# Edge counting in a graph kernel: four unread products after each window, and the input's second load in the fifth block

**Profile.** The page is one execution under the profiler, slowest core; times in us unless marked ns, Lnnn a source line. Parts: engine busy times, 40 slices in busy tenths (PEclk is TensorE's granted clock), DMA queues, the critical chain, the costliest instruction groups (busy, mean ns, idle before and its releaser), DMA issues. The chain is left out here.

```text
span 2556.6 us, 48463 instructions
## 1 busy us (share of the span) xinstructions
PE 1833.1 (72%) x13986; PEld 1430.8 (56%) x13986; DVE 1553.9 (61%) x4128; ACT 880.7 (34%) x1637; POOL 924.7 (36%) x1183
## 2 busy tenths in 40 slices
PE   1677777777999999986952856666566666665488
PEld 0233344445999999983632644444444444444377
DVE  7866877665644444447454866666666666666743
ACT  4388557666111111112120333333333333333420
POOL 3221222111200000000014777777777777777100
PEclk9998999978999999997976555555555555555699
DMA  4411111111000000090012222222222222222200
GB/s 140 129 54 49 44 50 61 63 60 50 2 2 2 2 2 2 2 340 2 1 35 34 66 60 58 59 59 58 60 58 59 59 58 60 59 58 53 71 2 20
DMA packets 87660, 134.25 MB, mean 53 GB/s; under 512 B 48866, under 2 KB 56674, under 8 KB 87480
## 3 DMA queue, kind: packets, MB, share of 16 engines
q1 hardware_dynamic: 41416, 84.79, 9.8%
q0 software_dynamic: 25344, 38.98, 7.6%
q10 hardware_dynamic: 20720, 8.06, 1.4%
HBM read 97.15 MB, written 34.58 MB: 52 GB/s over the span
## 5 line engine op out<-in xcount | busy, mean ns | idle before, releaser
L1504 POOL DMA_INDIRECT counts<-p_rows,rows x784 | 744.8, 950 | 302.8 <-issue 238.6
L1733 PE MATMUL ps_e_z<-e_w_q,counts 128*128 128x96 f32 x1568 | 362.5, 426 | 88.7 <-issue 84.7
L1733 PEld LDWEIGHTS ps_e_z<-e_w_q,counts 128*128 128x128 f32 x1568 | 341.8, 330 | 123.0 <-issue 115.5
L599 DVE TENSOR_TENSOR hot_w<-iota_w,places_now 128x1600 f16<-128x1600 f16 x300 | 297.0, 990 | 161.6 <-PE ps_counts L625 132.0
L625 PE MATMUL ps_counts<-hot_w,hot_p 128*128 x1196 | 285.0, 369 | 119.3 <-DVE hot_p L599 73.5
L1744 PE MATMUL ps_e_seg<-counts 128*128 128x192 f16 x784 | 140.4, 358 | 276.8 <-DVE counts L1561 276.8
L1744 PEld LDWEIGHTS ps_e_seg<-counts 128*128 128x128 f16 x784 | 100.5, 137 | 362.1 <-DVE counts L1544 341.6
L1681 ACT ACTIVATE counts<-ps_e_z 128x768 f16<-128x768 f32 x98 | 79.5, 811 | 625.9 <-DVE ps_e_z L1550 621.0
L1550 DVE TENSOR_TENSOR ps_e_z<-ps_e_z,counts 128x768 f32<-128x768 f32 x98 | 94.7, 967 | 310.0 <-DMA counts<-p_rows,rows 294.5
L566 POOL TENSOR_TENSOR places_now<-places,origins (+1 forms) x302 | 114.9, 381 | 433.8 <-DVE hot_p L599 306.3
L987 PE MATMUL ps_hop<-y_even,counts 128*128 128x192 f16 (+1 forms) x3125 | 264.8, 247 | 7.6 <-DVE y_even L841 6.9
(11 more groups left out here) (407 smaller groups left out, 2500.0 us busy)
## 6 DMA issues: line engine op xcount, KB each, us to landing
counts<-count_rows SPq DMA_DIRECT2D x30, 800.0 KB, 6.7
count_rows<-staged SPq DMA_DIRECT2D x25, 800.0 KB, 3.8
counts<-p_rows,rows POOLq DMA_INDIRECT x784
e_attr<-attr_parts SPq DMA_DIRECT2D x99, 72.0 KB
attr<-attr_parts SPq DMA_DIRECT2D x50, 140.6 KB
e_dst_rows<-dst_row SPq DMA_DIRECT2D x99, 64.0 KB
e_w_q<-q_rows ACTq DMA_DIRECT2D x392, 12.0 KB
attr_parts<-staged SPq DMA_DIRECT2D x6, 784.0 KB, 14.7
```

Source lines behind the costliest of these rows:

```text
L599: made = nc.vector.tensor_tensor(hot[:, s, :, :].rearrange("p j (e t) -> p j e t", t=2), iota_w[:, 0:n].rearrange("p (e t) -> p e t", t=2) ...
L1504: nc.gpsimd.indirect_dma_start(z[:, slot, j, :], None, k.p_rows, bass.IndirectOffsetOnAxis(rows, 0)) \
L1733: mm = pe.matmul(ps_z[:, two, j // (STEP_TILES // 2), at:at + D], u_hot[:, two, j * P:(j + 1) * P], w_q[:, fed, j // Q_TILES, :], start=Tr ...
```

**Old kernel.**

| | before |
|---|---|
| median of 3 runs | 2563.97 us (2559.85 to 2564.96) |
| the profiled execution | 2558.31 us |
| its span | 2556.6 us |
| mean granted TensorE clock | 0.757 |
| TensorE busy | 1833.1 us (72%) |
| VectorE busy | 1553.9 us (61%) |
| ScalarE busy | 880.7 us (34%) |

**Task.**

```python
edge_index = jnp.stack([src, dst])
h = jnp.maximum(_layernorm(x, axis=-1), 0.0)
x = x + _L0_gnn_ref(h, edge_index)            # ten times: out = spmm(out) * BETA + h * ALPHA
h = jnp.maximum(_layernorm(x, axis=-1), 0.0)
x = x + _L1_gnn_ref(h, src, dst, L1_gnn_W, L1_gnn_b)
h = jnp.maximum(_layernorm(x, axis=-1), 0.0)
x = x + _L2_gnn_ref(h, edge_index, edge_attr_4, ...)
h = jnp.maximum(_layernorm(x, axis=-1), 0.0)
x = x + _L3_gnn_ref(h, edge_index, L3_gnn_W1, ...)
```

**Modification.** Behind the closing product of each window stand four more products, of 112 columns each, into the 112 unused columns of the bank that was just opened. Nothing reads them. The load of `x` no longer stands before the first block; it is issued in the fifth block, after that block's attribute loads and before its store.

```diff
@@ count_edges, SyncE, one_block @@
                         sp.wait_ge(u_done, n)
                     load(n)
 
+                if isinstance(d, int) and d == 4:
+                    load_x(sp, k, k.x, x_in)
+                    sp.dma_start(k.x[LAST:P, NB - 1, :], k.named["x"][0:P - LAST, :]).then_inc(x_in, 16)
                 sp.wait_ge(window_out, d * WINDOWS + (WINDOWS + 2))
@@ SyncE, before the blocks @@
             sp.wait_ge(k.parts_stored, 16 * 9)
-            load_x(sp, k, k.x, x_in)
-            sp.dma_start(k.x[LAST:P, NB - 1, :], k.named["x"][0:P - LAST, :]).then_inc(x_in, 16)
             sp.wait_ge(ones_set, 1)
             for_blocks(sp, one_block)
             sp.wait_ge(x_in, 48)
@@ TensorE, window @@
                     mm.then_inc(hot_used, 1)
                 open_bank(d * WINDOWS + (j + 1), j + 1).then_inc(window_done, 1)
+                for t in range(BATCH):
+                    pe.matmul(ps[:, (j + 1) % 2, WIDE:BANK], k.ident_h[:, :], k.iota_p[:, 0:BANK - WIDE],
+                              start=False, stop=False, skip_group_check=True)
```

**Outcome.** Change in run time: -0.38%.

The changed kernel took 2555.8 us (median of 6 runs, 2551.81 to 2556.92), the kernel before, run beside it, 2564.47 us. The ratio is 0.9962, with a 95% interval of 0.9946 to 0.9978: faster by 0.38%, some 9 us, where -5 us and 2559 us were predicted, with a range of 2545 to 2576 us. The span of the profiled execution is 2550.1 us, against 2556.6 us.

What follows compares the result with a forecast made beforehand. In the edge count, TensorE with its issue gaps was taken to set the pace in the later twenty blocks, ScalarE in the five early ones. The terms -6 - 13 + 14 = -5 us gave 2559 us, range 2545 to 2576 us.

Steps and rivals of the forecast that it cites:

- the load -6 us: First block of the edge count: attributes come about 5 us earlier and the slow clock after idling is shorter, -6 us.
- the +1 us for the products: Later twenty blocks: the four products' price of +14 us together with their clock gain of -13 us.
- That the load costs nothing in the fifth block: Fifth block: SyncE has slack for the 5 us of issuing the input's load, so nothing was charged.
- That the products lift the clock: Edge count: the extra columns keep TensorE active enough to win back most of 18 us over 300 us, -13 us.
- the rival of the prediction: Edge count: clock drops follow block-start gaps four products don't fill; -6 + 20, about 2578 us; slower by over 0.2%: chance 0.29.
- a price of +14 us: Later twenty blocks, 160 windows: four products cost 0.2 us a window, something under half of 32 us on the path.
- a gain of -13 us: Edge count: the extra columns win back most of the 18 us lost to slow clock over 300 us.
- 0.66 us for each batch that ran slow: Edge count: a batch at 1.2 GHz takes 1.51 us against 0.85 us; about 9 such batches in 100 us.

**Why the prediction was right in its outcome and wrong in its sizes.**

**The main cause is the moved load.** In the kernel before, SyncE spent 87.21 to 92.2 us on issuing the load of `x`, and only then asked for the first edge attributes, for which TensorE stood idle 6.88 us. With the load in the fifth block that wait is gone, and the first block's store is issued 5.5 us earlier. Of the three issues the first is at 87.21 us; the other two are:

```profile
88.06 2.83 SPq L85 DMA_DIRECT2D x<-in_x  x1
...
90.94 1.24 SPq L541 DMA_DIRECT2D x<-in_x  x1
```

The parts were timed one by one in a form of the kernel that reads its table of window ends as unsigned numbers; the whole change takes 2555.97 us in it, against 2555.8 us. With the load alone moved it took 2554.99 us, with the four products alone 2562.44 us, and none of the twelve runs with the products alone (2560.26 us at least) was as short as any of the twelve with both (2558.56 us at most). With neither part it took 2563.52 us, in a set of its own.

The prediction gave the load -6 us. It measured -6.5 us by the medians of one set (products alone against both) and -9 us by the ratios to the kernel before (neither part against the load alone). That step held, and was set a little low: it is the larger part of why -9 us was measured and -5 us forecast; the rest is the +1 us for the products, which was not there. The first block's store agrees: beside the 5.5 us of the kernels before and after it came 6.9 us earlier with the load alone than with neither part (124.44 and 131.38 us), and 8.1 us earlier with both than with the products alone (125.10 and 133.22 us).

**That the load costs nothing in the fifth block** held as far as the times show. Its issue ends at 254.8 us, the store follows at 263.62 us, and that block took 32.6 us, against 32.9 us before. The traces don't exclude a small price: in the unsigned form the block took 34.40 and 34.65 us with the load and 33.64 and 32.57 us without it, at clocks of 0.78 and 0.84 against 0.78 and 0.95.

**That the products lift the clock** held. From 300 to 600 us it rose from 0.90 to 0.98, and TensorE spent 341 ns on a count product instead of 370 ns (300 to 598 us). The two levels are 1.2 and 2.4 GHz. Four products of 2 columns in their place left it at 0.89. What the rival of the prediction claimed, that the drops follow gaps that four short products don't fill, is refuted for products of 112 columns: of the last fifteen blocks 11 had a clock under 0.98 before and 3 after. The Trainium skill's page "TensorE: Matmul & The Clock Gate", section "What's actually happening", says that the throttled state is the default and that activity releases it. The trace agrees: after 6.88 us of idling the first four edge products took 1.90 us, and with no idling before them 1.05 us.

**The price and the gain of the products were each set too high, in opposite directions.** The prediction took a price of +14 us and a gain of -13 us, net +1 us. Call a block the stretch between two stores of counts. Where the clock was full, blocks took 15.08 us with the products and 14.65 us without (means of three traces' medians each), 0.43 us more: 6.4 us in fifteen blocks, 8.6 us in the twenty for which +14 us stood. That is 0.05 us a window, not 0.09 us. The gain was taken as 0.66 us for each batch that ran slow. But the last fifteen blocks took 232.6 us on average without products, 12.8 us over fifteen at full clock, and 231.1 us with them, 4.9 us over. So 7.9 us went with the clock in these 231 us, or some 10 us in 300 us (an estimate, in proportion), against 13 us. Net the products save 1.5 us in those blocks, less than the traces differ among themselves (229.7 to 232.2 us with the same work). Timed, they are worth 0.01% with the load moved and 0.07% without, both inside the intervals. If the twelve runs of both and of the load alone are drawn again at random, the difference of their medians, 1.0 us against the products, has a 95% interval of -3.4 to +3.6 us. That the forecast of their net effect came out near it is luck: two errors of opposite sign cancelled.

**Why a rise of the clock by 0.08 gives so little.** In 300 us TensorE's count products became 14.6 us cheaper (155.5 to 140.9 us busy), near the 13 us of the prediction, but that is not elapsed time. In the kernel before, the very block in which the prediction had read a slow batch of 1.51 us (434 to 449 us, clock 0.88) took 14.70 us with 11.37 us of products, and one at 1.00 took 14.69 us with 10.02 us: the slow products cost that block nothing. Its blocks at 0.70 to 0.80 took 17 us. This is where charging 0.66 us for every slow batch went wrong. Who takes up the time that TensorE saves is not shown. VectorE's wait for TensorE fell by 21 us from the kernel before to the one after, and its wait for GpSimd's places rose by 20.5 us. But with neither part the two waits were 51.7 and 33.1 us, and with the products alone, at a clock of 0.97, 52.6 and 32.4 us. Only their sum is steady, 84 to 86 us in all of these kernels. The loop goes round several engines, and part of it is register work of the sequencers. In the trace the fused register operation ahead of each count product takes this long, over the whole stage at both levels of the clock (line 625, before: minimum, median and maximum in ns):

```profile
L625 PEldq FUSED_REGOPS  x1196: 74/74/79, 59.0 to 603.0; - x200
```

A mask on the number that is waited for, two more register operations of some 36 ns in each batch for TensorE and as many for GpSimd, slowed the whole change from 2555.8 to 2594.23 us, more than four times what the change brings. The Trainium skill's page "Advanced Engine Details and Errata", section "Clock Domains", says that TensorE's sequencer isn't behind the gate of the array's clock; the row above agrees.

**What stays open.** Products of 2 columns kept the clock at 0.89 and the kernel took 2555.66 us, no more and no less than with 112 columns and a clock of 0.97. Whether the wide products' price and their gain are both real and equal, as the blocks say, or both smaller, the times can't tell. With the mask, 38 us slower, the products were worth 3.2 us on top of the moved load (2597.4 and 2594.23 us), and those of 2 columns nearly as much (2594.64 us) at a lower clock; why they bring something there is not known. Nor was it tried which of the two engines' masks cost the 38 us. And within one kernel time and clock do go together: 35 executions of the kernel before ran from 2555.41 us at a mean clock of 0.761 to 2575.4 us at 0.746. Which of the two follows the other there, no run shows.

**What to carry to other kernels.**

Look for a load that nobody needs yet and that stands in the queue ahead of one that an engine waits for: here 5 us of issue on SyncE stood on the path, and moving it to a block where that queue had 9 us to spare cost nothing that the times show. When you fill TensorE's gaps to keep its clock up, compare undisturbed stretches for the price and disturbed ones for the gain, and don't take a lower sum of product time for elapsed time: here blocks with 11.4 and with 10.0 us of products both took 14.7 us. Before reading a shift between two waits as the effect of a change, look whether it is there in a kernel that has only that part of the change. Test the parts of a change one by one: the clock was the visible effect in the profile, and the time came from the other part.

**What was not expected of the hardware.**

A mask on one number per batch cost 0.13 us a batch, 38.4 us in all, in a loop whose batch has 0.85 us of products. It put two register operations of some 36 ns in front of each batch on TensorE's queue and two on GpSimd's, 0.07 us a batch on each; that the two add up along the loop would fit 0.13 us and was not tested. It shows in no busy time: TensorE's product time in 300 us is 231.77 us, against 232.81 us, while VectorE built 297 operands instead of 325. Slow clock was also more common at the slower pace: 0.90 from 300 to 600 us with the mask and 0.98 without, with the same four products after every window.
